# Row slots and the place of the residual's row in the last layer's graph and mixing stage

## The diff under test

G keeps the head matrices in slot 0 and puts the left score row into slot 1 and the right one into slot 2. M uses slots 0 and 1 in turn: the residual's row (projection bias) is fetched first and added to X between the stages of query and key, and the value's bias comes second, into slot 1. Every use of a slot still waits for the last reader of the use before.

```diff
--- before.py
+++ after.py
@@ -3426,7 +3426,7 @@
 
             t3 = norm_by_tiles(wo2, 8)
             G = lane("graph3", (0, 1, 2, 3), (0, 1, 2), (0, 1))
-            M = lane("mix3", (4, 5, 6, 7), (3, 4, 5, 6), (2,))
+            M = lane("mix3", (4, 5, 6, 7), (3, 4, 5, 6), (0, 1))
             segments.append((G, M))
             no_edge3 = view(7, 0)
 
@@ -3442,9 +3442,8 @@
             Vector(G, masks3, after=[t3.done])
             mats = G.load(row_slots, 0, head_mats, (P, 2 * P))
             ft = HeadMatrices(G, k, XNT, mats, (tok(3), tok(4)), after=[t3.done])
-            G.nrow = 1
-            al = row(G, "attn_l")
-            ar = row(G, "attn_r")
+            al, ar = [G.load(row_slots, i, rows[ROWS[name]:ROWS[name] + 1, :].to_broadcast([P, D]))
+                      for i, name in ((1, "attn_l"), (2, "attn_r"))]
 
             def head_scores(dve, step):
                 for r_, at in ((al, 64), (ar, 96)):
@@ -3467,14 +3466,14 @@
 
             q = LinearFeatures(M, k, [(PANELS["l3_qk"], XNT)], KC, act_col(k, fea(15), ACT.Identity, "l3_qb"), "A",
                                after=[t3.done])
+            pb3 = row(M, "l3_projb")
+            biased3 = Vector(M, lambda dve, step: dve.tensor_tensor(
+                X, X, pb3.ap.unsqueeze(1).to_broadcast([P, NT, D]), ALU.add), rows=[pb3], after=[t3.done])
             key = LinearFeatures(M, k, [(PANELS["l3_qk"] + 2, XNT)], KC, act_col(k, fea(16), ACT.Identity, "l3_kb"), "A")
             vb3 = row(M, "l3_vb")
             val = LinearTokens(M, k, [(PANELS["l3_v"], XNT)], 2, plus_row(tok(17), vb3), drain_after=[vb3],
                                rows=[vb3])
             vb3.freed = val.done
-            pb3 = row(M, "l3_projb")
-            biased3 = Vector(M, lambda dve, step: dve.tensor_tensor(
-                X, X, pb3.ap.unsqueeze(1).to_broadcast([P, NT, D]), ALU.add), rows=[pb3], after=[t3.done])
             poly = PolynomialAttention(M, k, fea(15), fea(16), tok(17), fea(18),
                                        [view(19, 0), view(19, 512), view(19, 1024), view(20, 0)], u(20)[:, 512:768],
                                        DH ** -0.5,
```

## What the kernel has to compute

```python
hh = xn.reshape(n, 12, 64)
ft = einsum('nhd,ed->nhe', hh, W_fc)              # head matrices, first half
a1 = einsum('nhd,hd->nh', ft, attn_l)             # score row, left
a2 = einsum('nhd,hd->nh', ft, attn_r)             # score row, right
e = leaky_relu(a1[src] + a2[dst], 0.2)            # softmax over the edges into dst
res = einsum('nhd,ed->nhe', hh, W_res)            # head matrices, second half
gnn = relu(res + segment_sum(alpha[:, :, None] * ft[src], dst))
q, k, v = split(xn @ w_qkv + b_qkv); A = (q * SCALE) @ k.T
mix = ((1 + A + A*A/2) / rowsum) @ v @ w_proj + b_proj
x = x + gnn + mix                                 # then the last feed-forward part
```

## The kernel as it stood

| | |
|---|---|
| median of three runs | 1602.64 us |
| profiled execution, its own time | 1601.39 us |
| its span | 1599.6 us |
| TensorE matmul busy (PE) | 1460.8 us, 91% of the span |
| VectorE busy (DVE) | 865.2 us, 54% |
| ScalarE busy (ACT) | 470.4 us, 29% |
| share of PE in the chain that ended last | 71%, DVE 19%, DMA 2% |
| mean granted TensorE clock | 0.945 |

### Profiler output for the unedited kernel

The page is one execution under the profiler, slowest core; times in us unless marked ns, Lnnn a source line. Parts: engine busy times, 40 slices in busy tenths (PEclk is TensorE's granted clock), DMA queues, the critical chain, the costliest instruction groups (busy, mean ns, idle before and its releaser), DMA issues.

```text
span 1599.6 us, 17148 instructions
## 1 busy us (share of the span) xinstructions
PE 1460.8 (91%) x6633; PEld 1077.3 (67%) x6633; DVE 865.2 (54%) x1475; ACT 470.4 (29%) x899; POOL 594.6 (37%) x367
## 2 busy tenths in 40 slices
PE   6998987999999999989999888899998989988998
PEld 3575654576778866779975758655666756655775
DVE  5542979993029999451345553563235673456214
ACT  1002654541027766234401012300212130342113
POOL 0000977780019899268900025300003930002243
PEclk9999998699999999979999688999998999999899
DMA  5334322323344337254404034014415111231400
GB/s 185 148 109 131 94 100 60 119 117 130 126 151 144 116 127 265 80 237 151 181 14 159 1 117 179 11 59 168 178 50 227 40 38 52 92 129 46 193 1 21
DMA packets 30481, 181.74 MB, mean 114 GB/s; under 512 B 4656, under 2 KB 5168, under 8 KB 13752
## 3 DMA queue, kind: packets, MB, share of 16 engines
q1 hardware_dynamic: 30400, 180.64, 31.5%
HBM read 167.25 MB, written 0.79 MB: 105 GB/s over the span
## 4 chain that ended last, share of the span: by engine, by line
PE 71%; DVE 19%; issue 3%; POOL 2%; ACT 2%; DMA 2%; SPq 1%; DVEq 0%; ACTq 0%; POOLq 0%
PE bank L576 17%; PE bank L447 10%; PE bank L547 5%; PE bank L354 4%; DVE arena L1385 4%; PE bank L355 4%; PE bank L356 4%; PE bank L1302 3%; PE bank L633 3%; PE bank L3045 2%; DVE arena L1408 2%; PE bank L2191 1%; PE bank L1091 1%; PE bank L1988 1%; PE bank L2009 1%
## 5 line engine op out<-in xcount | busy, mean ns | idle before, releaser
L1367 POOL TENSOR_TENSOR arena<-arena 128x1536 f32<-128x1536 f32 (+1 forms) x96 | 323.5, 3394 | 220.5 <-ACT arena L1337 219.9
L576 PE MATMUL bank<-panel,arena 128*128 128x384 f32 x1008 | 346.2, 492 | 1.7 <-DVE arena L902 1.2
L576 PEld LDWEIGHTS bank<-panel,arena 128*128 128x128 f32 x1008 | 191.8, 192 | 120.8 <-issue 5.3
L447 PE MATMUL bank<-arena,panel 128*128 128x256 f32 x1044 | 252.4, 386 | 5.9 <-DMA panel<-in_panels 2.3
L295 POOL TENSOR_TENSOR later_weight_low<-panel,later_weight_high 128x384 fp32r<-128x384 f32 x102 | 108.2, 1094 | 374.1 <-ACT later_weight_high L289 374.0
L1337 ACT ACTIVATE arena<-bank 128x512 f32<-128x512 f32 x384 | 203.2, 601 | 138.5 <-PE bank L1302 80.5
L447 PEld LDWEIGHTS bank<-arena,panel 128*128 128x128 f32 x1044 | 200.2, 193 | 41.5 <-issue 3.4
L1385 DVE TENSOR_REDUCE arena<-arena 128x32 f32<-128x2048 f32 x96 | 219.5, 2286 | 4.4 <-POOL arena L1367 1.0
L1302 PE MATMUL bank<-gate_pairs,gate_stack 128*128 128x512 f32 x384 | 157.5, 503 | 22.8 <-ACT arena L1337 12.8
L295 POOL TENSOR_TENSOR weight_low<-panel,weight_high 128x384 fp32r<-128x384 f32 x96 | 100.8, 1086 | 51.9 <-ACT weight_high L289 51.9
L1302 PEld LDWEIGHTS bank<-gate_pairs,gate_stack 128*128 128x128 f32 x384 | 75.0, 199 | 61.4 <-ACT arena L1337 15.8
(11 more groups left out here) (386 smaller groups left out, 2336.1 us busy)
## 6 DMA issues: line engine op xcount, KB each, us to landing
panel<-in_panels SPq DMA_DIRECT2D x128, 1152.0 KB, 7.0
row_pair<-in_rows SPq DMA_DIRECT2D x14, 384.0 KB, 10.6
row<-in_rows SPq DMA_DIRECT2D x13, 384.0 KB, 5.6
gate_stack<-query_high SPq DMA_DIRECT2D x32, 96.0 KB, 2.2
gate_stack<-query_low SPq DMA_DIRECT2D x32, 96.0 KB, 2.1
gate_stack<-node_high SPq DMA_DIRECT2D x16, 192.0 KB, 2.7
gate_stack<-node_low SPq DMA_DIRECT2D x16, 192.0 KB, 3.2
arena<-in_x SPq DMA_DIRECT2D x2, 768.0 KB, 5.5
```

Of the source, the lines that this page charges most:

```text
L447: mm = pe.matmul(ps, w[:, c, o * P:(o + 1) * P], x[:, c, :], start=start, stop=stop)
L576: mm = pe.matmul(ps, x[:, c, t * P:(t + 1) * P], w[:, c, :], start=start, stop=stop)
L1367: pool.tensor_tensor(z, z, q, ALU.mult).then_inc(*self.multiplied[i].by)
```

## Measured

Change in run time: -0.37%.

The kernel after the change takes 1596.96 us (median of five runs, 1594.67 to 1597.78) against 1602.64 us before (1601.43 to 1603.94): a ratio of 0.9963, 95% interval 0.995 to 0.9977, or 5.7 us faster. The forecast was 7.5 us. The profiled execution of after has a span of 1593.8 us.

The account below looks back on a forecast made before the run. TensorE was taken as the bound, full except where VectorE keeps it waiting. Score row 2.5 plus residual's row 5.0 made 7.5 us, so 1602.6 - 7.5 = 1595.1 us, range 1591.5 to 1598.5.

Parts of the forecast that it names:

- The score row, said to give 2.5 us: Head scores: own slot ends them about 4.1 us sooner; panel wait stays, 1.56 us of keys moves behind; 2.5 us saved.
- The residual's row, said to give 5.0 us: Behind the value projection: row wait and addition, 6.35 us, go; TensorE idled 5.89 us; ScalarE paces last heads; 5.0 us saved.
- Removed is no work, only waiting.: Both touched waits: the change removes only waiting, 7.5 us in sum, passed on whole.
- The rival: TensorE's fuller stream: clock 0.86 for 1.00 over some 80 us costs 13 us, about 1608 us; chance of slower 0.03.

Follow-up runs that it names:

- the new order alone: Kernel before, slots and loads unchanged, but addition's planned time 0.0 and an empty stage of 2.0 between query and key: 1606.62 us, ratio 1.0025.
- the whole change in the old order: Changed kernel, but addition's planned time 0.0 and an empty stage of 2.0 ahead of the attention, restoring TensorE's earlier order: 1593.02 us, ratio 0.994.

## Looking back

### Why the forecast came out near, and where it failed

**The main cause.** The change made the kernel 5.7 us faster (1602.64 to 1596.96 us), and what did it is the right score row in a slot of its own: with that alone the kernel went from 1603.17 to 1595.64 us. Before, the row's load stood behind a slot still in use. VectorE waited 4.07 us for it, TensorE in turn waited 2.29 us for the key panels and 2.81 us for the scores, and the matmuls behind these gaps ran at a lowered granted clock, 0.60 and then 0.72. The residual's row, for which VectorE had waited 4.59 us, gave nothing net. In the traced executions the last layer's segment, from the first query matmul to the addition of the graph part, shrank by 6.61 us, in three parts:

| part | segment, us |
|---|---|
| score row in a slot of its own (alone: 109.95 to 102.93) | -7.02 |
| residual's row fetched early, order of the matmuls as before (102.93 to 99.89) | -3.04 |
| the order of the matmuls that comes with the moved addition (99.89 to 103.34) | +3.45 |

Each figure is a difference of two single traces. The kernel times bear out the first part, and the sign of the third: the new order alone cost 3.45 us (ratio 1.0025, interval 1.0015 to 1.0034). The second part is less sure, 1595.64 to 1593.02 us, as the six runs behind 1595.64 spread from 1591.27 to 1598.55. It is also a net figure: with the residual's load back in front of the key panels, the last value drain came 1.19 us later (68.89 against 67.70 us).

**The score row, said to give 2.5 us.** The chain was right: with its own slot the row arrives early, the head scores end 4.0 us sooner (4.1 said), the wait for the first key panel stays, since the residual's row now takes the blocked place in the DMA queue (2.42 us where the matmuls keep their old order), and the first half chunk of keys goes behind the scores. TensorE's idle time up to there fell by 2.47 us (2.29 + 2.81 to 2.63). What was missing is the clock. The forecast had read a granted clock of 0.86 over 25 us behind these gaps and used it only as a danger; as an estimate, 25 x (1 - 0.86) = 3.5 us were to be had there. Before, the granted clock was 0.60 and 0.72 in the ten microseconds behind these gaps, and 1.00 after. With the slots as before but the two gaps filled with matmuls whose results nobody reads, the stretch from the scores' transpose to the last value drain took 42.22 us in place of 45.50. So 3.28 us of what the earlier score row brings are TensorE's clock. In the kernel with the score row alone, this is why 4.0 us of earlier scores became 7.0 us. The Trainium skill, "TensorE: Matmul & The Clock Gate", section "HAM oscillation — how this bites in real kernels", describes a kernel whose matmuls start at the lower clock behind each wait, and counts that loss beside the waits themselves. The trace agrees: six records of the key projection took 1.56 us in the changed kernel and 2.93 us with the residual's row alone, where they ran at a granted clock of 0.50 behind a gap of 6.25 us. A granted clock of 1.00 is the 2.4 GHz level and 0.50 the 1.2 GHz level.

**The residual's row, said to give 5.0 us.** This is the step that failed. The forecast let the last heads of the edge softmax follow at once when the row's wait (4.59 us) and addition (1.76 us) were gone, short only of some of ScalarE's pace. TensorE's idle time there fell from 6.38 us (5.89 + 0.49) only to 4.47 (2.73 + 1.74), by 1.91 us. The 2.73 us were a new wait. The moved addition also takes its 2.0 of planned time with it, so the attention's first score matmuls now stand directly behind the value projection and wait for its last drain, which VectorE reaches only behind a head of the softmax. Behind that wait the granted clock was 0.50 for 5.86 us, and the attention's first eight score matmuls took 2.08 us, against 1.13 in the trace where the wait is gone. With the data moved as in the change and the 2.0 left where they were, that wait vanished, TensorE idled 5.93 us instead of 7.56 over the segment, and the kernel took 1593.02 us. Even there 3.04 us of idle time stayed at this place, so 5.0 was too much without the new wait as well: 6.38 - 3.04 = 3.34 us.

**"Removed is no work, only waiting."** This is true of the instructions and false of the time. TensorE's busy time in the segment fell by 2.22 us (98.00 to 95.78) with the same matmuls. It fell less than the 3.28 us of the first stretch, as TensorE lost some back behind the new wait: from the last value drain on, the granted clock was 0.84 after and 0.90 before.

**The sum.** The forecast of 7.5 us of waiting stands against 4.39 us of waiting and 2.22 us of clock. Two errors of opposite sign, 3.1 us too much waiting saved and 2.2 us of clock not seen, brought 1595.1 near 1596.96 us. That they nearly cancel is luck. The split was wrong too: the forecast gave two thirds of the gain to the residual's row. With that row alone moved and the score row left as it was, the kernel took 1602.88 us against 1603.17, no gain (ratio 0.9997, interval 0.9987 to 1.0006): TensorE's later waits fell by only 1.44 us, its first gap grew by 1.15 us, as the key matmuls that used to fill it now stood behind the late scores, and its busy time grew by 0.32 us.

**The rival.** The forecast's way to a slower kernel was a lower clock over a fuller stream of matmuls, 13 us of cost. The first stretch went the other way: fuller there was faster, 1.00 in place of 0.60 and 0.72. The clock did move against the change in its last stretch, 0.84 for 0.90, and that is among what the 5.7 us already include. The order of the matmuls did that: with the old order the clock from the last value drain on was 0.94. Why two shorter waits (2.73 and 1.74 us) cost more clock than one of 5.89 us had before, no run here isolates.

### What to carry to other kernels

When a stage moves inside a fixed plan of engine programs, its planned time moves too and reorders the other engines: here the new order cost 3.45 us of the segment, over half of what the change kept, and an empty stage in the old place gave it back. Look at the granted clock behind a wait of TensorE before you price its removal: where it is below 1.00, the wait can be worth more than its length. Here 4.0 us of earlier scores became 7.0 us. In an in-order DMA queue ask of each row not only which slot it takes but what stands behind it while it waits: with the score row alone nothing blocked the key panels and the last value drain came 1.19 us sooner than with the whole change in the old order.

### What the runs showed of the hardware

Filling idle TensorE time with matmuls of no use made the kernel faster: 1601.77 to 1598.64 us, ratio 0.9977 (0.9965 to 0.999), by 22 added matmuls in two gaps of 2.29 and 2.81 us. Behind 2.29 us of idle, then 1.56 us of work, then 2.81 us of idle, the granted clock of the next 5 us was 0.60; behind one gap of 2.63 us it was 1.00; behind one of 6.25 us it was 0.50. These differ in the amount of idle time as well as in how it lay, and no run parts the two. The length of the last gap alone does not settle the clock: behind the same wait of 2.73 us for the last value drain, the same eight matmuls took 2.08 us in the changed kernel and 1.14 us with the residual's row alone.
